# Adding D*u to a product on VectorE instead of opening the sum with it on TensorE

**Profile.** The page is one execution under the profiler, slowest core; times in us unless marked ns, Lnnn a source line. Parts: engine busy times, 40 slices in busy tenths (PEclk is TensorE's granted clock), DMA queues, the critical chain, the costliest instruction groups (busy, mean ns, idle before and its releaser), DMA issues.

```text
span 457.2 us, 8951 instructions
## 1 busy us (share of the span) xinstructions
PE 429.9 (94%) x3624; PEld 312.3 (68%) x3624; DVE 372.1 (81%) x399; ACT 287.2 (63%) x406; POOL 324.4 (71%) x155
## 2 busy tenths in 40 slices
PE   8898998899998999999999799999999999999996
PEld 5334776676675776677678676677667887786872
DVE  2568998889789899978569789997758899898881
ACT  4449685696784655866855465594866678566410
POOL 2013985698787867687688667686788899799770
PEclk9899999899999999999999799999999999999999
DMA  8409600002456300001099300001048700000201
GB/s 279 168 13 362 228 2 0 1 1 8 141 160 208 94 1 1 24 4 5 29 249 235 111 0 2 2 24 6 1 141 253 223 8 1 24 1 1 70 0 47
DMA packets 29112, 35.79 MB, mean 78 GB/s; under 512 B 15184, under 2 KB 17872, under 8 KB 29072
## 3 DMA queue, kind: packets, MB, share of 16 engines
q1 hardware_dynamic: 29072, 35.23, 25.5%
HBM read 30.80 MB, written 4.42 MB: 77 GB/s over the span
## 4 chain that ended last, share of the span: by engine, by line
PE 46%; DVE 18%; POOL 9%; issue 8%; ACT 5%; POOLq 1%; DVEq 0%; ACTq 0%
PE dbu_ps L654 15%; PE y_ps L667 13%; DVE h L886 13%; POOL prod L514 9%; DVE u L849 4%; PE work_ps L577 3%; PE work_ps L611 3%; PE work_ps L582 3%; PE work_ps L592 2%; PE dbu_ps L611 2%; DVE x_sb L839 1%; ACT sz L711 1%; PE work_ps L604 1%; PE y_ps L632 1%; PE work_ps L573 1%
## 5 line engine op out<-in xcount | busy, mean ns | idle before, releaser
L514 POOL TENSOR_TENSOR prod<-h,c_rep 128x1024 f32<-128x1024 f32 x127 | 298.7, 2370 | 81.8 <-DVE h L886 67.2
L886 DVE TENSOR_TENSOR_SCAN h<-d_a,dbu_ps 128x512 f32<-128x512 f32 x256 | 293.2, 1201 | 27.5 <-PE dbu_ps L654 25.5
L792 ACT ACTIVATE d_a<-dt,a_neg 128x512 f32<-128x512 f32 x256 | 177.2, 718 | 91.7 <-DVE h L886 91.2
L654 PEld LDWEIGHTS dbu_ps<-diag,dtu_rows 64*128 64x128 f32 x2048 | 127.5, 188 | 60.9 <-issue 37.7
L654 PE MATMUL dbu_ps<-diag,dtu_rows 64*128 64x128 f32 x2048 | 151.7, 286 | 14.5 <-DVE h L886 13.0
L667 PE MATMUL y_ps<-ident,prod 128*128 128x128 f32 x1024 | 139.6, 280 | 1.0 <-POOL prod L514 1.0
L667 PEld LDWEIGHTS y_ps<-ident,prod 128*128 128x128 f32 x1024 | 113.0, 142 | 27.9 <-issue 14.3
L577 PE MATMUL work_ps<-w_z,xn 128*128 128x512 f32 x60 | 30.3, 605 | 0.0
L849 DVE SCALAR_TENSOR_TENSOR u<-work_ps,vec,u 128x511 f32<-128x511 f32 (+2 forms) x36 | 26.4, 735 | 3.5 <-ACT u L742 3.1
L573 PE MATMUL work_ps<-xn,w_x 128*128 128x512 f32 x48 | 26.3, 631 | 0.0
L520 POOL TENSOR_TENSOR rstd<-var_eps,minus_half 128x4 f32<-128x4 f32 x4 | 4.6, 1146 | 29.7 <-DVE var_eps L835 29.6
(11 more groups left out here) (90 smaller groups left out, 259.0 us busy)
## 6 DMA issues: line engine op xcount, KB each, us to landing
c_rep<-c_dram SPq DMA_DIRECT2D x32, 512.0 KB, 5.2
diag<-diag_dram SPq DMA_DIRECT2D x48, 128.0 KB, 4.3
x_sb<-in_x_rows SPq DMA_DIRECT2D x4, 512.0 KB, 3.5
xt_sb<-in_x_cols SPq DMA_DIRECT2D x4, 512.0 KB, 3.6
diag_dram<-diag SPq DMA_DIRECT2D x16, 128.0 KB, 7.0
out_cols<-xt_sb SPq DMA_DIRECT2D x8, 256.0 KB, 2.1
diag<-in_ada_w SPq DMA_DIRECT2D x3, 512.0 KB, 6.4
w_x<-in_in_x_w SPq DMA_DIRECT2D x1, 512.0 KB, 6.9
```

What stands on the lines that cost most here:

```text
L514: nc.gpsimd.tensor_tensor(prod[:, g % RP].rearrange("p n t -> p (n t)"), h[:, g % RH].rearrange("p n t -> p (n t)"), c_rep[:, j, :], ALU.m ...
L654: op = nc.tensor.matmul(bank[:, k * P:(k + 1) * P], lhsT=rows[lane, k, :], rhs=diag[lane, (b * SETS + j) % RS, k].rearrange("p t n -> p (t ...
L792: nc.scalar.activation(d_a[:, i % RA, :], dt[:, q % RT, :], ACT.Exp, scale=a_neg[:, a_col:a_col + 1]).then_inc(da_ready, 1)
L886: nc.vector.tensor_tensor_scan(h[:, g % RH, n, :], d_a[:, i % RA, :], dbu, 0.0, ALU.mult, ALU.add).then_inc(scan_done, 1)
```

**Starting point.**

- median of 3 runs: 457.97 us (455.93 to 459.21)
- the profiled execution: time, span: 458.94 us, 457.2 us
- TensorE busy: 429.9 us, 94%
- VectorE busy: 372.1 us, 81%
- GpSimd busy: 324.4 us, 71%
- ScalarE busy: 287.2 us, 63%
- mean granted TensorE clock: 0.985 of full speed
- chain of waits by engine: TensorE 46%, VectorE 18%, GpSimd 9%, issue 8%, ScalarE 5%
- chain of waits, the opening transposes (L632): 1%
- L632, transposes of u: 64, 273 ns each (median)
- L726, scaling of u: 16, 707 ns each (median)

**Task.**

```python
u = silu(conv(x_in) + conv_b)
dt = softplus(dt_r @ dt_proj_w.T + dt_proj_b)
def step(h, inp):
    dt_t, B_t, C_t, u_t = inp
    h = h * exp(dt_t[:, :, None] * A) + (dt_t * u_t)[:, :, None] * B_t[:, None, :]
    return h, einsum('bdn,bn->bd', h, C_t)
...
y = ys + u * D_param
y = y * silu(z)
return einsum('bsd,ed->bse', y, out_proj_w)
```

**Modification.** The scaling on ScalarE and the four opening transposes on TensorE are gone. VectorE instead multiplies u by D and adds it, in place, to the first state's half of the product of group 2 of each chunk (`SKIP_J = 2`), after GpSimd has written that product. The addition stands 3.1 positions behind the product in VectorE's list and 1.2 positions ahead of the sum that reads it. The first transpose of the first sum now opens the bank, and the sum of group 2 also waits for the addition.

```diff
+    SKIP_J = 2
...
-                put(q * PASS - 8 if q > 0 else -4, "act", "skip", c, b)
-                put(q * PASS + 2, "pe", "y_start", b, c)
+                put(2 * group_no(b, c, SKIP_J) + 2 + SUM_LAG - 1.2, "dve", "skip", b, c)
...
-                elif what[0] == "y_start":
-                    b, c = what[1:]
-                    q = b * C + c
-                    pe.wait_ge(du_scaled, q + 1)
-                    if q == 1:
-                        pe.wait_ge(taken["dt"], 1)
-                    elif q >= 2:
-                        pe.wait_ge(gated, q - 1)
-                    for k in range(KT):
-                        op = nc.tensor.matmul(y_ps[q % 2][:, k * P:(k + 1) * P], lhsT=u_of(c, b)[:, k * P:(k + 1) * P],
-                                              rhs=ident[:], is_transpose=True, start=(k == 0), stop=False, skip_group_check=True)
-                    op.then_inc(y_started, 1)
...
+                    if j == 0 and q == 1:
+                        pe.wait_ge(taken["dt"], 1)
+                    elif j == 0 and q >= 2:
+                        pe.wait_ge(gated, q - 1)
+                    if j == SKIP_J:
+                        pe.wait_ge(du_added, q + 1)
...
-                                                  start=False, stop=(j == J - 1 and n == 1 and k == KT - 1),
+                                                  start=(j == 0 and n == 0 and k == 0),
+                                                  stop=(j == J - 1 and n == 1 and k == KT - 1),
...
-                    nc.scalar.activation(u_of(j, b), u_of(j, b), ACT.Copy,
-                                         scale=vec[:, at["d_param"] + j:at["d_param"] + j + 1]).then_inc(du_scaled, 1)
...
-                        act.wait_ge(y_started, q - RU + 1)
+                        act.wait_ge(du_added, q - RU + 1)
...
+                elif what[0] == "skip":
+
+                    b, c = what[1:]
+                    g = group_no(b, c, SKIP_J)
+                    one = prod[:, g % RP, 0, :]
+                    dve.wait_ge(prod_ready, g + 1)
+                    nc.vector.scalar_tensor_tensor(one, u_of(c, b), vec[:, at["d_param"] + c:at["d_param"] + c + 1], one, ALU.mult,
+                                                   ALU.add).then_inc(du_added, 1)
```

More of the change, by code:

```diff
@@ L153, in mamba_block @@
         dt_ready = sem("dt_ready")
-        du_scaled = sem("du_scaled")
+        du_added = sem("du_added")
         dtu_dve = sem("dtu_dve")
         dtu_pool = sem("dtu_pool")
-        y_started = sem("y_started")
         diag_ready = sem("diag_ready")
@@ L660, in _ @@
                     g = group_no(b, c, j)
+                    q = b * C + c
+                    if j == 0 and q == 1:
[4 more added lines that the diff above has]
+                        pe.wait_ge(du_added, q + 1)
                     if g < G - 1:
@@ L666, in _ @@
                         for k in range(KT):
-                            op = nc.tensor.matmul(y_ps[(b * C + c) % 2][:, k * P:(k + 1) * P],
+                            op = nc.tensor.matmul(y_ps[q % 2][:, k * P:(k + 1) * P],
                                                   lhsT=prod[:, g % RP, n, k * P:(k + 1) * P], rhs=ident[:], is_transpose=True,
-                                                  start=False, stop=(j == J - 1 and n == 1 and k == KT - 1),
+                                                  start=(j == 0 and n == 0 and k == 0),
+                                                  stop=(j == J - 1 and n == 1 and k == KT - 1),
                                                   skip_group_check=True)
@@ L718, in stage @@
                     return
[L719 to L725, removed]
-                    nc.scalar.activation(u_of(j, b), u_of(j, b), ACT.Copy,
-                                         scale=vec[:, at["d_param"] + j:at["d_param"] + j + 1]).then_inc(du_scaled, 1)
-                    return
                 ps = bank_of[kind, j, b]
```

**Predicted.** TensorE and VectorE were taken to set the pace in turns. Savings of 4.6 us (transposes) and 3.5 us (scalings) against 4.4 us of added VectorE work summed to -3.7 us, so 454.3 us, range 449 to 460.

**Effect.** Change in run time: +0.9%.

The changed kernel takes 461.76 us (median of 4 runs, 460.28 to 463.13), against 457.38 us for the kernel before in the same session (455.93 to 459.21). The ratio is 1.009, with a 95% interval of 1.0061 to 1.0119: slower, by 4.4 us between the medians and 4.1 us by the ratio.

A forecast was written before the change was run, and what follows sets the result against it.

The forecast's parts named there:

- 4.6 us saved on TensorE: Removed sets of four transposes count only where TensorE leads, 1% of the chain in the table: about 4.6 us saved.
- 3.5 us saved on ScalarE: Two removed scalings per batch turn are chain links, over three turns up to 4.3 us; 3.5 taken.
- 4.4 us of new work on VectorE: Six additions, in first and last chunks, lengthen VectorE's own queue where scans stand back to back: 6 x 0.73 us.
- What the removal brings: Dropping ScalarE's scalings and TensorE's transposes saves 4.6 and 3.5 us, 8.1 in all.
- six links: Two ScalarE scalings per batch turn, ahead of freeing the taps and of the silu, over three turns: up to 4.3 us.
- The price of 0.85 us for a set: Each of sixteen sets of four transposes stands in the chain of waits at 0.85 us, 13.6 us for all.
- What the additions cost: Sixteen added VectorE instructions of the same kind as a tap, 0.73 us for almost the same shape, 11.7 us in all.
- Which additions count: Those of a batch's first and last chunks lengthen VectorE's queue, 4.4 us; the two middle chunks' are nearly free.
- The wait for the product: Should be over when VectorE reaches it, as two scans of 1.20 us and more lie between.
- The forecast's warning, priced at 466 us: GpSimd's product is late, VectorE stands still before each addition, scans start later: about 466 us; slower by over 1%: 0.14.

**Why the prediction was wrong.**

It said 454.3 us (449 to 460), made of 4.6 us saved on TensorE, 3.5 us saved on ScalarE, and 4.4 us of new work on VectorE. The time was 461.76 us, outside the range and on the other side. The sum as measured is -7.4 us for what was removed, +6.4 for the additions' time in VectorE's queue and +5.2 for contention, together +4.2; the forecast had -8.1, +4.4 and nothing.

**The cause of the measured outcome.** The additions cost 11.6 us and what they replace gave back only 7.4. What turns the sum is contention between VectorE and GpSimd for SBUF: an addition whose two data operands both lie in SBUF and a GpSimd product hold each other up. With the same sixteen additions reading one operand from PSUM the kernel took 456.58 us, 5.2 us less than the change and no more than before. Most of it stands at one place, the first chunk: with only the first of the sixteen reading PSUM it took 458.44 us, 3.3 us less. In the first chunk the addition stood behind one GpSimd product (1.83 us where it needs 0.73), the diagonals' product behind the next (2.83 us, 0.67 when free), the scans came 2.76 us later, and TensorE idled for 3.23 us and then ran at half its clock, for another 1.5 us in that execution. Taking the first addition out altogether gave 457.74 us, 4.0 us less.

This is what the Trainium skill, "SBUF — State Buffer", section "SBUF: two separate sides", says of the port pair that VectorE and GpSimd share: it is "an exclusive lock, not a bandwidth split", taken for a whole instruction, by a VectorE instruction with two SBUF inputs too when GpSimd reads SBUF. The traces agree: the held addition ends 0.55 us after the GpSimd product (58.03 against 57.48), the diagonals' product likewise (60.79 against 60.24), and fourteen GpSimd products that start during an addition took 2.78 to 2.82 us instead of 2.36.

**What the removal brings: right in sum.** 8.1 us were forecast, and the removal alone took 450.14 us, 7.4 less than before. In its trace nine of the sixteen chunks are 0.42 to 0.55 us shorter than before (from the last scan of one chunk to that of the next). Nothing in the runs separates ScalarE's share of this from that of TensorE. The chain of waits before has 4.35 us of opening transposes, as the forecast took it, but only four scalings, 2.8 us, where the forecast counted six links and took 3.5: its first batch turn has none. The price of 0.85 us for a set was that of a single set in a stretch at half clock; the eight other sets on the chain stand there with 0.43 to 0.44 us. It was not used in the sum.

**What the additions cost: the step that failed.** The forecast took the price of a conv tap, 0.73 us, for "the same kind" of instruction. Kind and shape are the same, but a tap reads one operand from PSUM, the addition both from SBUF. Priced as a tap it was priced as an addition that reads PSUM, and that one does take 0.72 to 0.73 us all sixteen times. With both operands in SBUF the sixteen took 0.73 to 2.67 us. The 5.2 us of contention were put at nothing, and without them the kernel would have been no slower than before.

**Which additions count: half right.** Six of sixteen were counted, and those of each batch's two middle chunks held to be nearly free. The two profiles can be laid side by side, chunk by chunk: how much longer a chunk takes, from the last scan of the one before to its own, with the additions than with the removal alone (us, worked out from the ends of the scans in both traces; the very first chunk counts from its first scan):

| | chunk 1 | chunk 2 | chunk 3 | chunk 4 |
|---|---|---|---|---|
| batch 1 | 4.27 | 1.48 | 0.00 | 1.50 |
| batch 2 | 0.80 | 0.66 | 0.00 | 0.43 |
| batch 3 | 0.76 | 0.66 | 0.00 | 0.00 |
| batch 4 | 0.78 | 0.66 | 0.79 | 0.03 |

The third chunks, where TensorE leads, are free as forecast, up to the last batch. The second chunks are not: VectorE still leads there (in that of batch 2, from 178 to 202 us after the change, it is busy 23.75 of 24.00 us and TensorE 22.12, while in the third chunk, 202 to 227.7 us, TensorE is busy all 25.70 and VectorE 20.05), and each pays 0.66 us, about the whole addition. Of the last chunks, which were counted, those of batches 3 and 4 pay nothing to speak of. (The 1.48 holds a stretch at half clock that the other execution lacks.) Against the kernel with all additions reading PSUM the same count leaves 4.25 us in the first and 1.51 us in the fourth chunk of the first batch, and under 0.3 us in the others, apart from two that differ by such a stretch of the clock. So contention costs clearly at two places only. In the fourth chunk it is one addition of 2.67 us and a small layernorm step right after it that took 1.71 us instead of 0.33; the layernorm gives part of this back later (its normalisations are busy 9.6 us instead of 11.7 in the whole kernel). Elsewhere GpSimd's products are longer by 0.44 us, and the chunks are no longer for it. The queue's own share is 456.58 - 450.14 = 6.4 us, where 4.4 were forecast. Part of that is the clock: at a granted clock of 0.991 to 0.992 in both, the kernel with PSUM operands took 453.50 to 454.73 us and the removal alone 449.37 to 450.20, about 4 us apart. So 4.4 was near in size, though in part from the wrong chunks, which is luck.

**The wait for the product: right.** No addition stood at its semaphore. The forecast's warning, priced at 466 us, that VectorE would stand still because GpSimd was late named the right two engines and the wrong mechanism: neither waited for a result of the other, but each for the other's access to SBUF. An instruction held in that way shows in these traces as busy and long, and not as idle time.

**It could have been read before.** The kernel before has the diagonals' product eight times with one shape. Its line in the trace before (min/median/max in ns):

```profile
L865 DVE TENSOR_TENSOR diag<-ident_lane,bc_rows x8: 669/684/1844, 33.6 to 55.4; 128x512 f32<-128x512 f32 x8
```

Two SBUF operands: five of the eight took 0.67 to 0.69 us, before GpSimd's products run steadily, and the last three, which each met a running product, 1.83 to 1.84 us, right at the place where the first addition was to go. The taps, with an operand in PSUM, stay at 0.72 to 0.75 us beside the same GpSimd. That was the row to price the addition by, not the tap's.

What stays open: the granted clock differs from run to run (means of 0.973 to 0.992 in the runs with PSUM operands, which took 459.47 us at the lower end and 453.50 at the upper). At nearly equal clock the contention is worth 3.2 to 5.1 us, so that it is there without the clock, but its size is not sharper than that; and of the first addition's 4.0 us the part that comes through the clock is known from one execution of the changed kernel only.

**What to carry to other kernels.**

Before giving VectorE an elementwise instruction beside a busy GpSimd, look where its operands lie: with two data operands in SBUF the two engines held each other up here, and the price then comes from a row with the same operands at a place where GpSimd works, minimum and maximum, not a mean. One data operand in SBUF is no assurance either, as the layernorm below shows: look at the row. Place such an instruction apart from others of its sort, since two in a row can each be caught by a new GpSimd instruction, as here, where TensorE then idled for 3.23 us and went on at half its clock. If one operand can stay in PSUM, as a tap's does, put it there: the same sixteen instructions then ran beside GpSimd without a delay on either side (0.72 to 0.73 us each, GpSimd's products 298.9 us in all against 298.7 before).

**What the runs showed of the hardware that was not expected.**

- A held addition or diagonals' product ended 0.55 us after the GpSimd product that held it (all ten held additions in the trace after), less than the 0.73 or 0.67 us that it takes alone; so its cost is the remainder of the other one plus 0.55 us.
- Who had waited longer went first: the GpSimd product that was due before the diagonals' product ran ahead of it. So the two VectorE instructions in a row waited for two products (1.83 and 2.83 us), but when the first had an operand in PSUM the second waited for one (0.72 and 1.19 us).
- GpSimd pays as well: a product that starts during an addition takes 2.78 to 2.82 us instead of 2.36.
- A VectorE instruction with a single data operand in SBUF can be held too. The layernorm's normalisation reads and writes one SBUF tile, with mean and scale per partition. Three of its sixteen took 2.44 to 2.45 us in the kernel before, and each ended 0.15 us after a GpSimd product that ran beside it. Its line (min/median/max in ns):

```profile
L839 DVE TENSOR_SCALAR x_sb<-x_sb,mean_var,rstd x16: 390/408/2450, 7.8 to 251.9; 128x256 f32<-128x256 f32 x16
```
